# Rebuilding the setup of a fused modulated-FFN kernel: load queues, first product in four banks, int8 rounding, decoder units split over two engines

**Profiler page.** One profiled execution on the slowest core, in us unless ns is written; L12 is line 12 of the kernel. 1 busy time (PEld: TensorE's weight loads), 2 busy tenths in 40 slices (PEclk: granted clock), 3 DMA queues, 4 the chain that ended last, 5 costly groups with the idle time before them and its releaser, 6 DMA issues. The chain is left out here.

```text
span 443.6 us, 6268 instructions
## 1 busy us (share of the span) xinstructions
PE 370.6 (84%) x1914; PEld 307.3 (69%) x1914; DVE 326.4 (74%) x614; ACT 288.7 (65%) x410; POOL 151.4 (34%) x160
## 2 busy tenths in 40 slices
PE   2446996996686989898989898989898969888996
PEld 1445885965664878687868786878687748677785
DVE  2867789777976898689868986897689758764452
ACT  1423761567389956995699569956995699475620
POOL 2441690044003811391139113911371146031011
PEclk9967998698598999899989998999899989997999
DMA  6981000480000000300020002000100000010011
GB/s 205 436 315 50 0 0 1 142 285 0 1 1 1 1 1 1 96 1 1 10 85 0 0 4 90 0 0 16 33 0 1 23 25 3 0 49 0 0 49 47
DMA packets 13416, 21.92 MB, mean 49 GB/s; under 512 B 1744, under 2 KB 10576, under 8 KB 12752
## 3 DMA queue, kind: packets, MB, share of 16 engines
q1 hardware_dynamic: 13392, 21.62, 13.9%
HBM read 17.42 MB, written 4.19 MB: 49 GB/s over the span
## 5 line engine op out<-in xcount | busy, mean ns | idle before, releaser
L1260 PE MATMUL pbank<-wst,gelu 128*128 128x258 f32 x512 | 129.4, 387 | 0.4
L1260 PEld LDWEIGHTS pbank<-wst,gelu 128*128 128x128 f32 x512 | 93.5, 191 | 12.7 <-issue 0.5
L793 DVE SCALAR_TENSOR_TENSOR cv<-hbank,convw_s,cv 128x504 f32<-128x504 f32 x64 | 47.4, 742 | 56.8 <-ACT cv L476 56.7
L483 ACT ACTIVATE hid<-cv 128x512 f32<-128x512 f32 x64 | 75.2, 1174 | 3.5 <-DVE cv L801 3.3
L401 POOL TENSOR_TENSOR rstd<-ln_stat,minus_half 128x1 f32<-128x1 f32 x32 | 23.2, 724 | 133.4 <-DVE ln_stat L892 133.4
L1145 PE MATMUL hbank<-xq_hi,w1q 128*128 128x512 f32 x128 | 48.4, 462 | 18.4 <-DVE cv L801 16.9
L476 ACT ACTIVATE cv<-hbank,convb_s,convw_s 128x512 f32<-128x512 f32 x64 | 49.4, 775 | 12.1 <-PE hbank L1145 12.0
L415 POOL TENSOR_TENSOR square_sum<-square_sum,square 128x512 f32<-128x512 f32 x36 | 46.2, 1283 | 29.4 <-ACT square L507 29.1
L801 DVE SCALAR_TENSOR_TENSOR cv<-hbank,convw_s,cv 128x504 f32<-128x504 f32 x64 | 46.9, 733 | 0.0
L1145 PE MATMUL hbank<-xq_lo,w1q 128*128 128x512 f32 x128 | 44.7, 434 | 0.0
L1104 PE MATMUL gbank<-modw_s,xm 128*128 128x256 f32 x128 | 38.9, 438 | 6.3 <-DVE y L743 6.3
(11 more groups left out here) (140 smaller groups left out, 604.4 us busy)
## 6 DMA issues: line engine op xcount, KB each, us to landing
xt_in<-in_x_t SPq DMA_DIRECT2D x8, 512.0 KB, 5.4
xs<-in_x SPq DMA_DIRECT2D x8, 512.0 KB, 7.9
xs<-in_dec_w SPq DMA_DIRECT2D x1, 3840.0 KB, 15.9
out<-xs SPq DMA_DIRECT2D x7, 512.0 KB, 3.2
hid<-in_w_t SPq DMA_DIRECT2D x2, 1024.0 KB, 9.4
gelu<-in_fc_t SPq DMA_DIRECT2D x1, 1024.0 KB, 18.7
gelu<-in_proj_t SPq DMA_DIRECT2D x1, 1024.0 KB, 20.7
modw_s<-in_mod_w SPq DMA_DIRECT2D x1, 256.0 KB, 2.8
```

What stands on the lines that cost most here:

```text
L483: nc.scalar.activation(hid[:, :, c], cv[:, c % 4, :], ACT.Silu).then_inc(silu_done, 1)
L793: nc.vector.scalar_tensor_tensor(out=o[:, :, 1:SEQ], in0=h[:, :, 0:SEQ - 1], scalar=convw_s[:, c, 0:1], in1=o[:, :, 1:SEQ], op0=ALU.mult, ...
L1260: nc.tensor.matmul(pj[:, 0:C + 2], gelu[:, p, c, t * P:(t + 1) * P], wst[:, c, :], start=(c == 0), stop=(c == HC - 1))
```

**Old kernel.**

| | before |
|---|---|
| median of 3 runs | 447.57 us |
| profiled execution, its time | 445.83 us |
| its span in the profile | 443.6 us |
| mean granted TensorE clock | 0.923 |
| TensorE matmul busy | 370.6 us (84%) |
| VectorE busy | 326.4 us (74%) |
| ScalarE busy | 288.7 us (65%) |
| GpSimd busy | 151.4 us (34%) |

**Task.**

```python
# layer 0, conditioned matmul
styles = w @ (affine_w * gain).T + affine_b
ws = weight[None, :, :] * styles[:, None, :]
dcoefs = rsqrt(sum(ws * ws, axis=2) + 1e-08)
y = einsum('blc,oc->blo', x * styles[:, None, :], weight)
y = clip(y * dcoefs[:, None, :] + bias, -256, 256)
# layer 0, FFN: weights rounded to -1, 0, 1 by their mean absolute value
wq = clip(round(w / mean(abs(w))), -1, 1) * mean(abs(w))
h = act_quant(y) @ w1q.T
h = silu(depthwise_conv3(h))
x = x + act_quant(h) @ w2q.T
# layer 1, a weight per sequence from the decoder, then an FFN
U = (mu @ W_dec + b_dec).reshape(B, 257, 30)
param = einsum('bik,kj->bij', U, V)
out = einsum('bsd,bde->bse', x, param[:, :-1]) + param[:, -1:]
x = x + layernorm(gelu(out @ sign_round(W_fc).T)) @ sign_round(W_proj).T
```

**Change tried.**

1. The condition, the style bias and the product's bias are loaded on ScalarE's queue; the second x group and fc are loaded before the decoder's weights.
2. The first group's product goes to four banks, one for each token tile, and starts without the demodulation factors; bias and factors follow. Its bias and factor splits have semaphores of their own.
3. w1 and w2 are multiplied by their scale on ScalarE into int8 (a cast that rounds), and clamped to -1..1 by one VectorE pass. Only the w1 sum stays ahead of the steps; w2's is moved behind the w1 rounding, the scales of fc and proj into step 0.
4. VectorE takes decoder units 0 to 3 during the hidden layer of step 0, ScalarE units 4 to 7 after its last silu, one instruction of 64 columns for each rank. On TensorE `proj_sums` and `offset_product` move to later places, on VectorE `norm_tables` to the end of the step. GpSimd rounds fc before proj, and no longer w2.

```diff
         @block.sync
-            for h in range(2):
-                sp.dma_start(cond_s[:, h * BATCHES:(h + 1) * BATCHES], cond_t).then_inc(ld_style, 16)
             sp.dma_start(stylew_s, style_w).then_inc(ld_style, 16)
-            sp.dma_start(styleb_s[:, :], style_b).then_inc(ld_style, 16)
             sp.dma_start(modw_s[:, :, :], mod_w).then_inc(ld_mod, 16)
-            sp.dma_start(bias_s[:, :], mod_bias.to_broadcast([P, C])).then_inc(ld_mod, 16)
...
+            sp.dma_start(xt_in[:, 1, :, :], x_t[:, :, GT:2 * GT]).then_inc(ld_xt[1], 16)
+            sp.dma_start(raw["fc"], fc_t.rearrange("p a b -> p (a b)")).then_inc(ld_w["fc"], 16)
             sp.dma_start(decw_s, dec_w).then_inc(ld_dec, 16)
...
         @block.scalar
+            for h in range(2):
+                act.dma_start(cond_s[:, h * BATCHES:(h + 1) * BATCHES], cond_t).then_inc(ld_style, 16)
+            act.dma_start(styleb_s[:, :], style_b).then_inc(ld_style, 16)
+            act.dma_start(bias_s[:, :], mod_bias.to_broadcast([P, C])).then_inc(ld_bias, 16)
...
+            def round_weight(n, name):
+                act.wait_ge(wscale_step, 4 * n + 3)
+                nc.scalar.activation(w_int[:, n % 2, :], raw[name], ACT.Copy, scale=wstat[:, n, 2:3])\
+                  .then_inc(w_rounded, 1)
+            def take_unit(unit):
+                k, r = divmod(unit, KP // 8)
+                r *= 8
+                act.wait_ge(u_ready, unit + 1)
+                for q in range(min(8, RANK - r)):
+                    take = nc.scalar.activation(u_all[:, k, :, r + q],
+                                                unit_bank(unit)[:, q * BATCHES:(q + 1) * BATCHES], ACT.Identity,
+                                                bias=decb_s[:, k, r + q:r + q + 1])
+                take.then_inc(u_taken, 1)
...
                 if setup == 0:
-                    act.wait_ge(w1_quant, 3)
-                    act.wait_ge(w2_quant, 3)
+                    round_weight(1, "w2")
                 for c in range(HC):
                     if b is not None:
                         centre_tap(num(b), c)
+                    if setup == 0 and c == 2:
+                        weight_sum(3, "proj")
...
+                if setup == 0:
+                    for unit in range(4, UNITS):
+                        take_unit(unit)
                 if setup == -1:
+                    round_weight(0, "w1")
+                    weight_sum(1, "w2")
                     weight_sum(2, "fc")
...
         @block.vector
-            def ternary_w1():
...
+            def ternary(n, to, done):
+                dve.wait_ge(w_rounded, n + 1)
+                nc.vector.tensor_scalar(to.rearrange("p a b -> p (a b)"), w_int[:, n, :], 1.0, -1.0, ALU.min, ALU.max)\
+                  .then_inc(done, 1)
...
                     if setup == 0 and c == 0:
+                        weight_scale(2)
+                    if setup == 0 and c == 3:
                         weight_scale(3)
-                    if setup == 0 and c in (4, 6):
-                        decoder_unit(c // 2)
+                    if setup == 0 and c >= 4:
+                        decoder_unit(c - 4)
...
                 if setup == -1:
-                    decoder_unit(0)
-                    decoder_unit(1)
+                    ternary(0, w1q[:, :, :], w1_quant)
...
-                if setup == 0:
-                    decoder_unit(4)
...
-                if setup == 0:
-                    decoder_unit(5)
-                    norm_tables()
                 if setup == -1:
-                    weight_scale(2)
+                    weight_scale(1)
+                    ternary(1, w2q[:, :, :], w2_quant)
...
                 if b is not None:
+                    hidden_quantise(b, range(2, TT))
                     if setup == 0:
-                        decoder_unit(6)
-                        decoder_unit(7)
-                    hidden_quantise(b, range(2, TT))
+                        norm_tables()
...
         @block.tensor
+            def first_modulated():
+                pe.wait_ge(xm_ready, CK)
+                for t in range(TT):
+                    for k in range(CK):
+                        nc.tensor.matmul(first_bank(t)[:, 0:C],
+                                         xm[:, k, t * P:(t + 1) * P], modw_s[:, k, :], start=(k == 0), stop=False)
+                pe.wait_ge(sel_ready, 1)
+                pe.wait_ge(demod_split, 1)
+                for t in range(TT):
+                    mm = nc.tensor.matmul((hbank[1] if t >= 2 else gbank[0])[:, t % 2 * C:(t % 2 + 1) * C],
+                                          sel[:, t * P:(t + 1) * P], demod_parts[:, :], start=True, stop=True)
...
+                pe.wait_ge(bias_split, 1)
+                for t in range(TT):
+                    mm = nc.tensor.matmul(first_bank(t)[:, 0:C],
+                                          sel[:, t * P:(t + 1) * P], bias_parts[:, :], start=False, stop=True)
...
                 if setup == 0:
-                    decoder_unit(4)
-                    decoder_unit(5)
-                    proj_sums()
+                    for unit in range(4, UNITS):
+                        decoder_unit(unit)
                 if setup == -1:
-                    decoder_unit(0)
-                    decoder_unit(1)
+                    weight_total(1)
...
                 if setup == 0:
-                    offset_product()
+                    proj_sums()
...
                 if setup == 0:
-                    decoder_unit(6)
-                    decoder_unit(7)
+                    offset_product()
```

More of the change, by code:

```diff
@@ L142, in adaln_ffn_program @@
         rstd = sb("rstd", [P, TT])
+        w_int = hq[:, 4:8, :].rearrange("p a b -> p (a b)").bitcast(INT8).rearrange("p (s n) -> p s n", s=2)
         raw = {
@@ L158, in adaln_ffn_program @@
         ld_mod = sem("ld_mod")
+        ld_bias = sem("ld_bias")
         ld_w = {n: sem("ld_" + n) for n in raw}
@@ L176, in adaln_ffn_program @@
         wscale_step = sem("wscale_step")
+        w_rounded = sem("w_rounded")
+        demod_split = sem("demod_split")
+        bias_split = sem("bias_split")
         w1_quant = sem("w1_quant")
@@ L182, in adaln_ffn_program @@
         u_copied = sem("u_copied")
+        u_taken = sem("u_taken")
         u_last_step = sem("u_last_step")
@@ L242, in unit_bank, with first_bank @@
             return pbank[unit % 2] if unit < 4 else hbank[unit - 4]
+        def first_bank(t):
+            return (gbank[1], hbank[0], hbank[2], hbank[3])[t]
         def total_bank(n):
-            return pbank[n] if n < 2 else hbank[n]
+            return pbank[n % 2]
         def num(g):
@@ L295, in _ @@
             sp.dma_start(declb_s, dec_last_b.to_broadcast([P, P])).then_inc(ld_dec, 16)
-            sp.dma_start(raw["fc"], fc_t.rearrange("p a b -> p (a b)")).then_inc(ld_w["fc"], 16)
             sp.dma_start(raw["proj"], proj_t.rearrange("p a b -> p (a b)")).then_inc(ld_w["proj"], 16)
-            sp.dma_start(xt_in[:, 1, :, :], x_t[:, :, GT:2 * GT]).then_inc(ld_xt[1], 16)
             sp.dma_start(v_s, v_t).then_inc(ld_ln, 16)
@@ L355, in modulate @@
                 pool.wait_ge(ld_xt[g[1] % 2], 16 * (half_of(g) + 1))
-                pool.wait_ge(setup_dve, 2)
+                pool.wait_ge(setup_dve, 3)
                 wait_past(pool, y_psum, 2 * n)
@@ L363, in modulate @@
                         ALU.mult).then_inc(xm_ready, 1)
-                pool.wait_ge(setup_dve, 5)
+                pool.wait_ge(consts_ready, 8)
                 nc.gpsimd.tensor_copy(
@@ L368, in modulate, with ternary_raw @@
                   .then_inc(sel_ready, 1)
-            def ternary(n, name, to, done):
+            def ternary_raw(n, name, done):
                 w = raw[name]
@@ L377, in ternary @@
                 pool.wait_ge(done, 2)
-                nc.gpsimd.tensor_scalar(to, w, 1.0, -1.0, ALU.min, ALU.max).then_inc(done, 1)
+                nc.gpsimd.tensor_scalar(w, w, 1.0, -1.0, ALU.min, ALU.max).then_inc(done, 1)
             def scaled_proj():
                 w = raw["proj"]
-                ternary(3, "proj", w, proj_quant)
+                ternary_raw(3, "proj", proj_quant)
                 pool.wait_ge(proj_quant, 3)
@@ L431, in step @@
                 if isinstance(j, int) and s == 0:
+                    ternary_raw(2, "fc", fc_quant)
                     scaled_proj()
-                    ternary(2, "fc", raw["fc"], fc_quant)
                 if a2 is not None:
@@ L449, in _ @@
             modulate((0, 0))
-            ternary(1, "w2", w2q[:, :, :].rearrange("p a b -> p (a b)"), w2_quant)
             schedule(pool, step)
@@ L490, in take_demod @@
                 if isinstance(n, int) and n == 0:
-                    act.wait_ge(setup_dve, 12)
-                nc.scalar.activation(demod_b[:, u, :], gbank[0][:, :], ACT.Copy).then_inc(demod_ready, 1)
+                    act.wait_ge(bias_split, 1)
+                src = hbank[1] if isinstance(n, int) and n == 0 and u == 1 else gbank[0]
```

(92 more changed lines are left out.)

**Forecast.** Up to the first hidden matmul a chain of hand-overs, no engine, was the limit. Hidden layer about 10 us earlier, about 2, 2 and 1 lost, 4 to 5 regained: second step about 9 earlier, 439 us, range 434.5 to 443.5.

**Effect.** The kernel now needs 1.6% less time.

The changed kernel takes 439.82 us (median of four runs, 438.63 to 440.97) against 447.45 us for the kernel before (four runs, 446.12 to 447.77): the ratio is 0.9835, 95% interval 0.9809 to 0.9861, or 7.6 us less.

The account below looks back on a forecast made before the run.

Parts of the forecast that it names:

- the start of the hidden layer: Hidden layer in the setup step: to start about 10 us earlier, near 31 instead of 41.38.
- the losses before and in step 0: Before the first tap about 2 us lost to w2; in the first step about 2, and 1 for ScalarE's units.
- The w1 sum can begin 2 us earlier, the second scaling ends up near 21, 11 us earlier.: Setup before the hidden layer: fewer small loads on SyncE's queue let the sum start about 10.7; scaling starts about 21.
- the 4.1 put down: First product in the setup: eight matmuls, priced at twice 2.04 us.
- The eight small matmuls: Setup, after the product's main matmuls and before the second scaling: eight smaller matmuls, about 4 us.
- VectorE's single pass over w1, some 2.8 us.: Setup, before the low parts: one pass of estimated 2.8 us where two decoder units took about 1.9.
- Rounding w2 ahead of the first tap loses about 2 us.: Just ahead of the first tap: ScalarE rounds (1.9 us), VectorE clamps (2.8), against 3.2 already there; about 2 lost.
- The first step loses about 2 us by the proj sum and two units, and 1 by the units on ScalarE.: First step: ScalarE gains a 1.9 us sum, VectorE two units; ScalarE's 30 small instructions take 7.5 against 6.58 idle.
- The tail gives 4 to 5 us back.: End of the first step: VectorE loses four decoder units and the norm tables, saving some 4 to 5 us.
- The first tap of the second step comes 9 us earlier, and the steps behind are unchanged.: Second step's first tap, at 88.62 before: about 9 us earlier, with later steps unchanged.
- the other side: Whole kernel: the change makes it slower, chance 0.02.
- The strongest way to a slower kernel: First step, paced by ScalarE: 11 to 13 us added to its path against 10 gained, ending near 450 us.

**Why the prediction was right.**

**The main cause, in one sentence: before the change, VectorE's rounding of w1, stretched to 8.5 us by GpSimd's rounding of w2 beside it, and the single bank of the first product lay in series ahead of the hidden layer, and the change takes both away, so that the hidden layer starts 8.5 us earlier (32.84 instead of 41.38 us).** With one bank and the old rounding of w1 and w2 both put back, and the loads and decoder units as changed, it starts at 41.35 and the kernel takes 448.69 us, 1.0041 of the time before: the whole gain is gone. With the bank alone put back it took 441.13 us, with the rounding alone 443.31, against 439.82 as changed. Apart the two cost 1.3 and 3.5 us, together 8.9 (by the ratios to the kernel before 2.0, 4.3 and 9.2); this excess alone is not clear of the noise, but the traces show where it lies. With four banks the whole product is made while VectorE still rounds (ready at 22.3, the rounding done at 26.1), and with VectorE free the second half of the product waits 0.58 us for its bank. Only with one bank behind the rounding does TensorE stop, for 5.72 us, and make the second half after it.

**The forecast of 439 us and its range of 434.5 to 443.5 held (439.82), and the mechanism was right, but most terms of the sum were off, in both directions, and the closeness of the total owes something to luck.** In the pair of traces the start of the hidden layer brought 8.5 us instead of 10, the losses before and in step 0 were 4.5 instead of 5 and lay elsewhere than forecast, and its tail gave back 3.0 instead of 4 to 5.

1. *"The w1 sum can begin 2 us earlier, the second scaling ends up near 21, 11 us earlier."* The direction and the mechanism were right; the last scaling ran from 22.80 to 23.88, 9.1 us earlier. The load of w1 was issued 1.9 us earlier (2.31 instead of 4.20), but in the profiled execution its sum began only 0.55 us earlier (12.18 instead of 12.73). That execution's loads landed late: in the seven other kernels, which issue this load at the same time, the sum began at 10.53 to 11.15, as forecast (10.7), and the three that are the same up to there start the hidden layer at 30.97 to 31.08, as forecast (31). The Trainium skill, page "DMA: Bandwidth & Descriptors", section "Issuing engines are not separate DMA queues", says that starting DMAs from several engines at once saves only the time to issue them; the traces agree within the shift of the landing, 1.9 us of issue and 0.55 to 2.2 us at the sum. The product was mis-sized: a tile of it is four matmul records, so it has sixteen, not eight, and took 6.7 us (14.68 to 21.39) against the 4.1 put down. The eight small matmuls had been put at 4 us and took 1.3 (21.05 to 22.34), so the two errors nearly cancel by luck.
2. *"VectorE's single pass over w1, some 2.8 us."* It took 1.22. The 2.8 had been read from a pass beside a busy GpSimd. With w1 rounded again by three VectorE passes and GpSimd idle, a pass took 1.23 us, all three 3.8, and the kernel 440.03 us, as fast as changed. So, with the four banks in place, what cost the time was less the number of passes than GpSimd's rounding of w2 beside them, and taking that away is enough. Moving w1 alone while GpSimd still rounds w2, and one bank with VectorE's passes alone, were not tried.
3. *"Rounding w2 ahead of the first tap loses about 2 us."* It lost 0.5 (a lead of 8.5 us at the hidden layer, 8.0 at the first tap): ScalarE's 2.00 us ran while TensorE made the first hidden chunk, and VectorE's pass took 1.23.
4. *"The first step loses about 2 us by the proj sum and two units, and 1 by the units on ScalarE."* The first half of the step grew by 4.0 us, from 18.3 to 22.3 us. Without units 0 and 1 that stretch fell to 19.2 us, without the proj sum to 21.4; so the two units, put at VectorE's 2 us alone, were the larger part, since TensorE's next hidden chunk waits behind them. The units on ScalarE cost nothing: 30 instructions took 6.27 us, 0.21 each, and ended at 65.49, ahead of the transposed y at 66.57.
5. *"The tail gives 4 to 5 us back."* It gave 3.0 (12.4 us before, 9.4 after, from the maximum of the hidden layer to the first tap of the second step): units 4 to 7 put back on VectorE lengthened it by 2.1 us (11.5 instead of 9.4) and the kernel took 442.76 us. One of the four had run under another wait.
6. *"The first tap of the second step comes 9 us earlier, and the steps behind are unchanged."* It came 7.3 us earlier in the pair of traces (81.33 instead of 88.62), and the medians differ by 7.6; with the early landing it would have been some 9 us, an estimate: 10.3 at the hidden layer less the 1.25 lost from there to the tap. The steps behind are the same work, but their time isn't fixed: in the pair 2.9 us of the lead are lost later (the spans differ by 4.4, and the lead was still 7.3 behind ScalarE's table load late in step 1, at 104.46 instead of 111.77). Behind that place the granted clock differs. This is the view by windows, of before, then of after, then of the kernel with w1 on VectorE alone; its columns are the stretch, its length, the busy time and records of PE, PEld, DVE, ACT and POOL, the mean granted clock (between its levels of 1.2 GHz, 0.5, and 2.4 GHz, 1.0), the share of DMA and GB/s:

```profile
112.00:135.00 23.00, 16.97 (x72) 13.13 (x71) 18.42 (x28) 13.17 (x21) 0.00 (x0) 0.74 0.00 1
```

```profile
104.00:128.00 24.00, 19.12 (x74) 15.51 (x74) 19.23 (x31) 13.30 (x21) 0.00 (x0) 0.60 0.00 0
```

```profile
104.00:128.00 24.00, 17.22 (x71) 13.23 (x70) 18.49 (x28) 13.93 (x22) 0.00 (x0) 0.73 0.00 0
```

For much the same work, 72 and 74 matmul records, TensorE was busy 16.97 us at a mean clock of 0.74 and 19.12 at 0.60. So the lead was not lost by more work there: with w1 on VectorE alone, whose later steps are those of the changed kernel, the clock in this stretch was 0.73 and the span 436.2 us. From the first tap of step 1 to the end four of the seven kernels with an edit took 355.6 to 355.7 us, the other three and the changed one 357.7 to 358.7, and the kernel before 355.0. What puts an execution on one side or the other, chance or the places at which the work falls, was not tried.

**Why the other side did not come.** The strongest way to a slower kernel was that ScalarE's added 11 to 13 us would all lie on its path. They didn't: the rounding ran under the first hidden chunk and the units under the quantisation of y; of ScalarE's additions only the proj sum showed on the path (from the first tap to the maximum of the hidden layer 2.0 us less without it).

**What to carry to other kernels.**

Where a product, its scaling and a weight preparation stand in a row, price them as a chain: each reversal alone looked small here (1.3 and 3.5 us), both together cost 8.9, since only together do they make the second half of the product wait for the rounding. Before a duration is carried over to a new place, look at what GpSimd does in the same microseconds; the same VectorE pass over 128x2048 took 1.2 or 2.8 us here. Before a place early in a trace is read to the microsecond, look at the same place in other executions: the landing of the first loads moved it by up to 1.9 us here. Work moved into a stretch in which two engines hand banks to each other costs the hand-over too, not only its own time: two decoder units of 1.05 to 1.10 us each lengthened their stretch by 3.2.

**What the runs showed of the hardware.**

- A VectorE pass with scalars over 128x2048 f32 took 1.23 us alone and 2.79 us beside a GpSimd pass; from int8 to fp32r or bf16 it took 1.22 and 1.23 us, so the narrower source was no slower and no faster.
- The 128x1024 clip took 0.68 us at its shortest and 2.23 us beside GpSimd's modulation, in one and the same kernel. It need not be so beside every GpSimd pass: beside the scaling of proj it took 0.70 us, in the kernel without units 0 and 1, and GpSimd's eight passes 4.21 us instead of 3.66.
- ScalarE wrote 2048 int8 elements for each partition from f32, with a scale, in 2.00 us, and 30 copies of 64 columns from PSUM in 6.27 us.
